# A reordered schedule around the feed-forward part, and the output written as one tile

## The chip, the cores and the metric

The kernel runs as the same program on the 8 cores of one Trainium2 chip; core n computes batch element n, and the cores exchange nothing. The metric is the device time in microseconds of the slowest core, as the median over runs. The span in a profile is the time from the first to the last instruction on one core; the profile of an execution shows the slowest core, here core 7, and the trace has the others as well.

## The reference

For each batch element `x` is 512 positions by 128 features. Everything is float32.

```python
xn = layernorm(x)                                   # over the 128 features
k, v = xn @ Wk, xn @ Wv                             # 512 x 1024: 16 heads of 64
pos   = real(cumsum(v * exp(i t f)) * exp(-i t f))  # f: a frequency for each channel
assoc = real(cumsum(v * conj(kk shifted by one position)) * kk)   # kk = exp(10 i k)
s = ((pos * gate0 + assoc * gate1) / sqrt(t + 1)) @ Wo            # back to 512 x 128
h = gelu((xn / rms(xn)) @ ternary(w_up).T)          # 512 x 512
g = silu((h / rms(h)) @ ternary(w_down).T)          # 512 x 128
out = x + s * g
```

`ternary(w)` is sign(w) where |w| is above half of the mean of |w|, and 0 elsewhere. Both `rms` are root mean squares over a row, with 1e-8 added.

## The kernel before, in words

**Layout.** Partition p holds the four neighbouring positions 4p to 4p+3 (R = 4), so `xt`, `gt`, `res` and the output bank `ps_out` are all [128, 4, 128]. The 1024 channels are eight chunks of 128 (c = 0 to 7), with channels on the partitions and the 512 positions along the row.

**Two streams of chunks.** Each engine has one program, written out by hand, with a loop over c; the order in it is the schedule, and semaphores alone tie the engines together. For a chunk of the associative part TensorE (PE) makes `keys(c)` and `values(c)` (three matmuls of 512 columns each, L682), ScalarE (ACT) rounds the phase (`whole`, L538) and takes sine and cosine (`key_trig`, L545 to L548), VectorE (DVE) subtracts the rounded turns (`fraction`, L327), multiplies (`bind_even` L359, `bind_odd` L367), scans (L374) and sums (`sum_odd`, L378), and GpSimd (POOL) multiplies back (`probe_assoc`, L264) and adds (`sum_probed`, L270). PE then projects with `wo` (`project_summed`, L712). `values(c)` waits until `bind_odd(c-1)` has read its bank. The position part runs beside it at the places in `POSITION_AT = ((0,), (1,), (2,), (3, 4), (5,), (6, 7), (), ())`: `value_sums(p)` on PE (L682 with `xpd`), `outer_scaled(p)` on ACT (L554), `chunk_weights(p)`, `bind_pos(p)`, `scan_pos(p)` on DVE (L337 to L353), `turn_back(p)` (L252) and `y_sum(p)` (L258, L259) on POOL, and `project_parts(p)` on PE (L704), which also needs `part_weights(p)` from ACT (L561, four instructions for each p). `value_sums(p)` waits for the `chunk_weights(p-1)` that read its bank.

**The feed-forward part** is woven into that. ACT takes `sign(0)` and `sign(1)` (L573) at c = 2, DVE makes the ternary weights (`ternary`, L392) at c = 3 behind them, PE runs `up(0)` to `up(3)` (L743) at c = 3, and ACT `hidden(0)` to `hidden(3)` (Gelu, L577), which scale by `q`, the reciprocal of the input's rms that POOL makes at the start (L282). PE transposes the hidden tiles (`h_back(r)`, four transposes each, L752) at the end of c = 4, ACT copies them out (`copy_h`, L586), and PE multiplies them with the down weights (`down`, 32 matmuls, L759) at the end of c = 5, behind `project_lags` (nine matmuls, L734). For rms(h) ACT sums the squares (`squares(r)`, L582), divides (L657, it raises `s_hms`), POOL takes the root (L320, behind both positions of c = 5), ACT adds the epsilon and DVE inverts. Two banks serve all of it in turn (`ps_ff`), hence the waits on `s_gelu` and `s_hT` in `h_back`:

```python
                if r < 2:
                    pe.wait_ge(s_gelu, r + 3)
                else:
                    pe.wait_ge(s_hT, r - 1)
```

**The end.** After c = 7 PE waits for ACT's copy of the position products (`s_copied`, the copy is L666, itself waiting for `project_parts(7)`), adds them in with 16 matmuls (`spread`, L766), and projects the last chunk and the sums of chunk 6 (24 matmuls, L712). Then DVE gates and adds the input in two halves, even and odd positions (L505, L507, 256 columns each), and SyncE (SP) stores each half (L230, 128 KB, rows of 512 bytes).

GpSimd's start is also in the change: `input_rms()` issues the power for `q` between `k_low(0)` and `k_low(1)`; `k_low` and `v_low` (L237, L241) make the low parts of the split weights.

Of the kernel before, what the change touches and what calls it, by code (L numbers as in the profile page):

```python
# [88 lines left out]
def build(nc, x, params, w_k, w_v, w_v_t, w_o, w_up_t, w_down_t, out):  # L89
    ctx = ExitStack()  # L90
    with ctx:
# [123 lines left out]
        def _(sp):  # L215
# [10 lines left out]

            out_t = out.rearrange("(p a e) j -> p e a j", a=2, e=2)
            for e in (EVEN, ODD):
                sp.wait_ge(s_fin, e + 1)
                sp.dma_start(out_t[:, e, :, :], parity(res[:, :, :], e)).then_inc(s_store, 16)  # L230
            sp.wait_ge(s_store, 32)

        @block.gpsimd
        def _(pool):
# [37 lines left out]
            def input_rms():  # L272

                nc.gpsimd.tensor_tensor(sd, var, half, ALU.pow).then_inc(s_q, 1)
                pool.wait_ge(s_rstd, 1)
                pool.wait_ge(s_q, 1)
                nc.gpsimd.tensor_tensor(rms, sd, rstd, ALU.mult).then_inc(s_q, 1)
                pool.wait_ge(s_q, 2)
                nc.gpsimd.tensor_tensor(rms, rms, rms_eps, ALU.add).then_inc(s_q, 1)
                k_low(0)  # L280
                pool.wait_ge(s_q, 3)
                nc.gpsimd.tensor_tensor(q, rms, neg_one, ALU.pow).then_inc(s_q, 1)  # L282

# [15 lines left out]
            nc.gpsimd.tensor_tensor(rstd, var_eps, neg_half, ALU.pow).then_inc(s_rstd, 1)  # L299
            input_rms()  # L300
            k_low(1)
            v_low(0)
# [5 lines left out]
            for c in range(CB - 1):  # L308
                probe_assoc(c)
                sum_probed(c)  # L310
                for p in POSITION_AT[c]:
                    turn_back(p)
                    y_sum(p)
                if c == 0:
                    k_low(2)
                if c == 1:
                    v_low(2)
                if c == 5:
                    pool.wait_ge(s_hms, 1)
                    nc.gpsimd.tensor_tensor(h_rms[:, 1, :], h_rms[:, 0, :], half, ALU.pow).then_inc(s_hroot, 1)  # L320

        @block.vector
        def _(dve):
# [179 lines left out]
            dve.wait_ge(s_out, 1)  # L503
            for e in (EVEN, ODD):
                nc.vector.tensor_tensor(parity(res[:, :, :], e), parity(ps_out, e), parity(gt[:, :, :], e), ALU.mult).then_inc(s_res, 1)  # L505
                dve.wait_ge(s_res, e + 1)
                nc.vector.tensor_tensor(parity(res[:, :, :], e), parity(res[:, :, :], e), parity(xt[:, :, :], e), ALU.add).then_inc(s_fin, 1)  # L507

        @block.scalar
        def _(act):  # L510
# [63 lines left out]

            def hidden(r):
                act.wait_ge(s_up, r + 1)
                nc.scalar.activation(h[:, r, :], ps_ff[r % 2], ACT.Gelu, scale=q[:, r:r + 1]).then_inc(s_gelu, 1)  # L577
# [40 lines left out]
            for c in range(CB):  # L618
# [15 lines left out]
                if c == 2:  # L634
                    part_weights(3)
                    part_weights(4)
                    rotor_abs(2)
                    rotor_trig(2)
                    sign(0)
                    sign(1)  # L640
                if c == 3:
                    hidden(0)
                    hidden(1)
                    outer_scaled(POSITION_AT[3][1])
                    hidden(2)
                    outer_scaled(POSITION_AT[4][0])
                    hidden(3)
                    nc.scalar.activation(warm[:, :], warm[:, :], ACT.Silu)
                if c == 4:
                    for r in range(R):  # L650
                        copy_h(r)
                    squares(0)
                if c == 5:
                    for r in range(1, R):
                        squares(r)
                    act.wait_ge(s_hss, R)
                    nc.scalar.mul(h_rms[:, 0, :], h_sum[:, :], 1.0 / FF).then_inc(s_hms, 1)  # L657
                if c + 1 < CB and c != 3 and POSITION_AT[c + 1]:
                    outer_scaled(POSITION_AT[c + 1][0])
                if c + 1 in (1, 2, 5, 6, 7):  # L660
                    part_weights(c + 1)
                if c == 6:
                    act.wait_ge(s_hroot, 1)
# [6 lines left out]
        def _(pe):  # L670
# [75 lines left out]
            def h_back(r):  # L746
                if r < 2:
                    pe.wait_ge(s_gelu, r + 3)
                else:
                    pe.wait_ge(s_hT, r - 1)  # L750
                for f in range(FB):
# [40 lines left out]
            for c in range(CB):  # L792
# [13 lines left out]
                if c == 3:  # L806
                    up(0)
                    up(1)
                if c:
                    for p in POSITION_AT[c - 1]:  # L810
                        project_parts(p)
                for p in POSITION_AT[c][1:]:
                    value_sums(p)
# [4 lines left out]
                if c == 0:  # L818
                    lag_products(1).then_inc(s_lag, 1)
                if c == 3:  # L820
                    up(3)
                if c == 4:
                    for r in range(R):
                        h_back(r)
                if c == 5:
                    project_lags()
                    down()
# [34 lines left out]
```

## Time and profile before

| | |
|---|---|
| median of 3 runs | 80.87 us (80.05 to 80.87) |
| the profiled execution | 80.65 us |
| its span, slowest core (7) | 78.9 us |
| spans of the 8 cores | 77.3 to 78.9 us |
| PE busy | 62.6 us (79%) |
| DVE busy | 61.9 us (78%) |
| POOL busy | 60.7 us (77%) |
| ACT busy | 54.7 us (69%) |

The 1.75 us between the profiled execution's time and its span lie around the program. No engine is busy for more than four fifths of the span, so the order of the waits decides, and the granted clock of TensorE differs from core to core.

### The profile page before, as it was taken

The page shows a single profiled execution, that of the slowest core. Times are in us where ns is not written, and L with a number is a line of the kernel's source. Part 1 is how long each engine was busy: PE and PEld are TensorE (multiplying, and loading weights), DVE is VectorE, ACT ScalarE, POOL GpSimd, SP SyncE. Part 2 cuts the span into 40 slices and gives each one's busy share as a digit, 9 for nine tenths or more (in the row PEclk, how much of TensorE's full clock was granted, in tenths as well). Part 3 has the DMA queues.
Part 4 walks back from the last instruction along what each step waited for, and adds up shares of the span by engine and source line. Part 5 has one row for each costly group of instructions (what it writes and reads, how often), then busy time and mean ns, then how long its engine had stood idle before and what let it go on. Part 6 is the DMA issues. An engine that isn't in the chain of part 4 may idle for free.

```text
span 78.9 us, 1127 instructions; the slowest of 8 cores (77.3 to 78.9 us)
## 1 busy us (share of the span) xinstructions
PE 62.6 (79%) x303; PEld 47.1 (60%) x303; DVE 61.9 (78%) x139; ACT 54.7 (69%) x136; POOL 60.7 (77%) x69
## 2 busy tenths in 40 slices
PE   3999795599996867945999359998929999969800
PEld 1335572375653746914985227986918999769700
DVE  2199677999999989896889999899366799992160
ACT  3306787299998599999999579605897996094000
POOL 6738986995999999999709988999895869990000
PEclk9999999999999999999579995699999999999998
DMA  1368999400000000000000000000000000000004
GB/s 15 127 158 249 249 245 298 127 3 0 0 4 0 0 4 8 0 0 0 0 0 0 0 0 4 0 0 0 0 0 8 0 4 0 0 0 0 0 10 123
DMA packets 4166, 3.23 MB, mean 41 GB/s; under 512 B 320, under 2 KB 3392, under 8 KB 4160
## 3 DMA queue, kind: packets, MB, share of 16 engines
q1 hardware_dynamic: 4016, 3.15, 14.3%
q8 instruction: 2, 0.03, 0.2%
q14 instruction: 4, 0.03, 0.2%
q10 hardware_dynamic: 144, 0.02, 0.2%
HBM read 2.90 MB, written 0.26 MB: 40 GB/s over the span
## 4 chain that ended last, share of the span: by engine, by line
PE 39%; ACT 21%; DVE 20%; POOL 9%; issue 7%; DVEq 0%; ACTq 0%
PE psum L682 8%; PE psum L673 8%; PE psum L712 7%; ACT w_part L561 6%; PE psum L704 6%; PE psum L759 5%; POOL assoc L264 3%; DVE assoc L374 3%; PE psum L766 3%; DVE turn_r L327 2%; ACT turn_n L538 2%; DVE psum L367 2%; DVE assoc L378 2%; POOL assoc L270 2%; ACT trig L548 2%
## 5 line engine op out<-in xcount | busy, mean ns | idle before, releaser
L264 POOL TENSOR_TENSOR assoc<-assoc,trig 128x1024 f32<-128x1024 f32 x7 | 16.6, 2375 | 3.3 <-DVE assoc L378 3.3
L252 POOL TENSOR_TENSOR turned<-pos_s,rot 128x512 f32<-128x512 f32 x8 | 10.2, 1280 | 2.3 <-DVE pos_s L353 1.8
L712 PEld LDWEIGHTS psum<-wo,assoc 128*128 128x128 f32 x64 | 10.1, 227 | 0.7
L374 DVE TENSOR_TENSOR_SCAN assoc<-psum,assoc 128x255 f32<-128x255 f32 x16 | 10.1, 672 | 0.0
L561 ACT ACTIVATE w_part<-wo,coef 128x128 f32<-128x128 f32 x32 | 10.0, 400 | 0.0
L712 PE MATMUL psum<-wo,assoc 128*128 128x128 f32 x64 | 10.0, 310 | 0.0
L270 POOL TENSOR_TENSOR assoc<-assoc 128x512 f32<-128x512 f32 x7 | 9.3, 1333 | 0.6
L704 PE MATMUL psum<-w_part,y 128*128 128x256 f32 x32 | 8.0, 384 | 1.4 <-ACT w_part L561 1.4
L337 DVE SCALAR_TENSOR_TENSOR psum<-psum,rot,outer 128x128 f32<-128x128 f32 x16 | 4.9, 355 | 4.1 <-ACT outer L554 3.0
L682 PE MATMUL psum<-xnT_hi,wv_hi 128*128 128x512 f32 x8 | 4.2, 523 | 3.9 <-DVE psum L367 3.9
L673 PE MATMUL psum<-warm_pe 128*128 128x512 bf16 x16 | 6.2, 574 | 1.2 <-DVE warm_pe L427 1.2
L704 PEld LDWEIGHTS psum<-w_part,y 128*128 128x128 f32 x32 | 5.7, 190 | 2.2 <-issue 1.6
L538 ACT ACTIVATE turn_n<-psum 128x512 int32<-128x512 f32 x8 | 4.7, 590 | 3.2 <-PE psum L682 3.2
L367 DVE SCALAR_TENSOR_TENSOR psum<-psum,par,trig 128x512 f32<-128x512 f32 x8 | 6.0, 754 | 0.5
L359 DVE SCALAR_TENSOR_TENSOR assoc<-psum,par,trig 128x510 f32<-128x510 f32 x8 | 5.9, 741 | 0.5 <-ACT trig L548 0.5
L327 DVE SCALAR_TENSOR_TENSOR turn_r<-psum,turn_n 128x512 f32<-128x512 f32 x8 | 5.5, 682 | 1.1 <-ACT turn_n L538 1.1
L245 POOL TENSOR_TENSOR w_lag<-wo,coef 128x1536 f32<-128x1536 f32 x2 | 5.5, 2764 | 1.0 <-DVE coef L400 1.0
L554 ACT ACTIVATE outer<-psum,rot 128x128 f32<-128x128 f32 x16 | 5.0, 367 | 1.8 <-PE psum L682 1.8
L682 PE MATMUL psum<-xpd_hi,wv_hi 128*128 128x512 f32 x8 | 4.5, 562 | 1.6 <-DVE psum L337 1.2
L378 DVE TENSOR_TENSOR assoc<-psum,assoc 128x512 f32<-128x512 f32 x8 | 5.5, 690 | 0.2
L726 PE MATMUL psum<-w_lag,wvt 128*128 128x384 f32 x16 | 5.5, 485 | 0.0
L682 PE MATMUL psum<-xnT_hi,wk_hi 128*128 128x512 f32 x8 | 3.8, 480 | 1.9 <-DVE turn_r L327 1.4
(129 smaller groups left out, 165.4 us busy)
## 6 DMA issues: line engine op xcount, KB each, us to landing
wk_in<-w_k_dram SPq DMA_DIRECT2D x2, 256.0 KB, 5.9
wv_in<-w_v_dram SPq DMA_DIRECT2D x2, 256.0 KB, 4.9
wo<-w_o_dram SPq DMA_DIRECT2D x1, 512.0 KB, 6.8
wvt<-w_v_t_dram SPq DMA_DIRECT2D x1, 512.0 KB, 8.4
xt<-x_dram SPq DMA_DIRECT2D x1, 256.0 KB, 2.8
wu_in<-w_up_t_dram SPq DMA_DIRECT2D x1, 256.0 KB, 6.5
wd_in<-w_down_t_dram SPq DMA_DIRECT2D x1, 256.0 KB, 6.8
out_dram<-res SPq DMA_DIRECT2D x2, 128.0 KB, 2.2
```

The costliest lines, as they stand in the source:

```text
L252: nc.gpsimd.tensor_tensor(turned[:, :, :, :], pos_s[:, c % 2, :, :].unsqueeze(2).broadcast_to((P, 2, 2, NL)), chunk_rotors(c).unsqueeze(1) ...
L264: nc.gpsimd.tensor_tensor(rows, rows, trig[:, c % NT, :, :], ALU.mult).then_inc(s_aprobe, 1)
L270: nc.gpsimd.tensor_tensor(rows[:, COS, :], rows[:, COS, :], rows[:, SIN, :], ALU.add).then_inc(s_asummed, 1)
L327: nc.vector.scalar_tensor_tensor(turn_r[:, c % 2, :], ps_k, TURNS, turn_n[:, c % 2, :], ALU.mult, ALU.subtract).then_inc(s_r, 1)
L367: nc.vector.scalar_tensor_tensor(ps_assoc, ps_v[:, L:T].unsqueeze(1).broadcast_to((P, 2, L)), gate_assoc[:, c:c + 1], trig[:, c % NT, :, 0 ...
L374: nc.vector.tensor_tensor_scan(row, ps_assoc[:, j, 0:L - 1], row, 0.0, ALU.add, ALU.add).then_inc(s_ascan, 1)
L378: nc.vector.tensor_tensor(assoc[:, c % NP, :, ODD, :], ps_assoc, assoc[:, c % NP, :, EVEN, :], ALU.add).then_inc(s_asum, 1)
L561: nc.scalar.mul(w_part[:, c, n, :], wo[:, c, :], coef[:, c, n:n + 1]).then_inc(s_wpart, 1)
L673: nc.tensor.matmul(ps_k, warm_pe[:, 0:P], warm_pe[:, :], start=True, stop=True)
L682: last = nc.tensor.matmul(out, w[w_part][:, c * P:(c + 1) * P], data[x_part][:, :], start=(n == 0), stop=(n == 2))
L704: last = nc.tensor.matmul(ps_parts[:, side * 2 * DM:(side + 1) * 2 * DM], y[:, c % NY, side, :], w_part[:, c, 2 * side:2 * side + 2, :].re ...
L712: last_product = nc.tensor.matmul(ps_out[:, 2 * a + e, :], rows[:, j, :].rearrange("p (l a) -> p a l", a=2)[:, a, :], wo[:, c, :], start=( ...
```

## The change

The two halves of the end become one multiplication, one addition and one store. Besides that, several steps move. On POOL the power for `q` moves from the start to c = 2 and the power for rms(h) moves ahead of the positions of c = 5. On ACT `part_weights(4)` moves from c = 2 into c = 3, `part_weights(5)` to `(7)` move, `copy_h(0)` moves into c = 3, and the squares move; `hidden(0)` gets a wait for `q`. On PE `project_lags` moves from c = 5 to c = 2, `h_back(0)` to c = 3, the other `h_back` to before and behind `project_parts`, and `down` from the end of c = 5 to the end of c = 4.

```diff
@@ sync
-            out_t = out.rearrange("(p a e) j -> p e a j", a=2, e=2)
-            for e in (EVEN, ODD):
-                sp.wait_ge(s_fin, e + 1)
-                sp.dma_start(out_t[:, e, :, :], parity(res[:, :, :], e)).then_inc(s_store, 16)
-            sp.wait_ge(s_store, 32)
+            sp.wait_ge(s_fin, 1)
+            sp.dma_start(out.rearrange("(p r) j -> p (r j)", r=R), res[:, :, :].rearrange("p r j -> p (r j)")).then_inc(s_store, 16)
+            sp.wait_ge(s_store, 16)
@@ gpsimd, input_rms
-                k_low(0)
-                pool.wait_ge(s_q, 3)
-                nc.gpsimd.tensor_tensor(q, rms, neg_one, ALU.pow).then_inc(s_q, 1)
@@ gpsimd
             input_rms()
+            k_low(0)
             k_low(1)
...
             for c in range(CB - 1):
                 probe_assoc(c)
                 sum_probed(c)
+                if c == 5:
+                    pool.wait_ge(s_hms, 1)
+                    nc.gpsimd.tensor_tensor(h_rms[:, 1, :], h_rms[:, 0, :], half, ALU.pow).then_inc(s_hroot, 1)
                 for p in POSITION_AT[c]:
                     turn_back(p)
                     y_sum(p)
...
-                if c == 5:
-                    pool.wait_ge(s_hms, 1)
-                    nc.gpsimd.tensor_tensor(h_rms[:, 1, :], h_rms[:, 0, :], half, ALU.pow).then_inc(s_hroot, 1)
+                if c == 2:
+                    pool.wait_ge(s_q, 3)
+                    nc.gpsimd.tensor_tensor(q, rms, neg_one, ALU.pow).then_inc(s_q, 1)
@@ vector, the end
-            for e in (EVEN, ODD):
-                nc.vector.tensor_tensor(parity(res[:, :, :], e), parity(ps_out, e), parity(gt[:, :, :], e), ALU.mult).then_inc(s_res, 1)
-                dve.wait_ge(s_res, e + 1)
-                nc.vector.tensor_tensor(parity(res[:, :, :], e), parity(res[:, :, :], e), parity(xt[:, :, :], e), ALU.add).then_inc(s_fin, 1)
+            nc.vector.tensor_tensor(res[:, :, :], ps_out, gt[:, :, :], ALU.mult).then_inc(s_res, 1)
+            dve.wait_ge(s_res, 1)
+            nc.vector.tensor_tensor(res[:, :, :], res[:, :, :], xt[:, :, :], ALU.add).then_inc(s_fin, 1)
@@ scalar
             def hidden(r):
+                if r == 0:
+                    act.wait_ge(s_q, 4)
...
                 if c == 2:
                     part_weights(3)
-                    part_weights(4)
                     rotor_abs(2)
                     rotor_trig(2)
                     sign(0)
...
                     outer_scaled(POSITION_AT[3][1])
                     hidden(2)
+                    part_weights(4)
                     outer_scaled(POSITION_AT[4][0])
                     hidden(3)
+                    copy_h(0)
                     nc.scalar.activation(warm[:, :], warm[:, :], ACT.Silu)
                 if c == 4:
-                    for r in range(R):
+                    for r in range(1, R):
                         copy_h(r)
-                    squares(0)
+                    part_weights(5)
                 if c == 5:
-                    for r in range(1, R):
+                    for r in range(2, R):
                         squares(r)
                     act.wait_ge(s_hss, R)
                     nc.scalar.mul(h_rms[:, 0, :], h_sum[:, :], 1.0 / FF).then_inc(s_hms, 1)
+                    part_weights(6)
                 if c + 1 < CB and c != 3 and POSITION_AT[c + 1]:
                     outer_scaled(POSITION_AT[c + 1][0])
-                if c + 1 in (1, 2, 5, 6, 7):
+                if c < 2:
                     part_weights(c + 1)
+                if c == 4:
+                    squares(0)
+                    squares(1)
+                if c == 5:
+                    part_weights(7)
@@ tensor
             def h_back(r):
-                if r < 2:
-                    pe.wait_ge(s_gelu, r + 3)
-                else:
-                    pe.wait_ge(s_hT, r - 1)
+                pe.wait_ge(s_gelu, min(r + 3, R))
+                need(pe, s_hT, r - 1)
...
+                if c == 4:
+                    h_back(1)
                 if c:
                     for p in POSITION_AT[c - 1]:
                         project_parts(p)
+                if c == 4:
+                    h_back(2)
+                    h_back(3)
                 for p in POSITION_AT[c][1:]:
                     value_sums(p)
...
+                if c == 2:
+                    project_lags()
                 if c == 3:
                     up(3)
+                    h_back(0)
                 if c == 4:
-                    for r in range(R):
-                        h_back(r)
-                if c == 5:
-                    project_lags()
                     down()
```

## Rows read from the trace of the kernel before

**Rows 1.** Spans and mean granted clock of two cores, from the view of all cores

```profile
core 2: 77.3 us, clock 0.994
...
core 7: 78.9 us, clock 0.952
```

**Rows 2.** The chain that ended last on core 7: start, length, what (us)

```profile
62.10 3.57 PE psum L759 x32
```

**Rows 3.** Timeline, core 7, DVE and POOL: start, length, instruction, idle before it

```profile
11.06 1.02 DVE L425 SCALAR_TENSOR_TENSOR trig<-turn_r 128x512 f32<-128x512 f32 x1
...
10.10 1.44 POOL L241 TENSOR_TENSOR wv_lo<-wv_in,wv_hi 128x128 fp32r<-128x128 f32 x2
```

**Rows 4.** The same for core 2, near the end

```profile
68.93 1.05 DVE L500 TENSOR_TENSOR assoc<-assoc,trig 128x512 f32<-128x512 f32 x1
...
67.73 1.69 POOL L270 TENSOR_TENSOR assoc<-assoc 128x512 f32<-128x512 f32 x1
```

**Rows 5.** Timeline, core 2, ACT and DVE, 33 to 39 us

```profile
33.54 2.45 ACT L561 ACTIVATE w_part<-wo,coef 128x128 f32<-128x128 f32 x8
...
36.15 0.68 DVE L327 SCALAR_TENSOR_TENSOR turn_r<-psum,turn_n 128x512 f32<-128x512 f32 x1
37.81 0.75 DVE L392 SCALAR_TENSOR_TENSOR wu<-h,wthr,psum 128x512 fp32r<-128x512 f32 x1 [0.99 <-ACT psum L573]
```

**Rows 6.** Timeline, core 2, PE from 47 us

```profile
47.13 0.50 PE L682 MATMUL psum<-xnT_hi,wv_hi 128*128 128x512 f32 x1 [0.88 <-DVE psum L367]
...
48.62 1.10 PE L712 MATMUL psum<-wo,assoc 128*128 128x128 f32 x8
49.55 1.89 PE L704 MATMUL psum<-w_part,y 128*128 128x256 f32 x8
51.09 0.58 PE L682 MATMUL psum<-xpd_hi,wv_hi 128*128 128x512 f32 x1
...
51.97 1.04 PE L752 MATMUL psum<-signed,h 128*128 128x128 f32 x8
...
60.32 3.73 PE L759 MATMUL psum<-wd,hT 128*128 128x128 f32 x32
63.80 0.48 PE L682 MATMUL psum<-xnT_hi,wv_hi 128*128 128x512 f32 x1
...
65.52 1.89 PE L704 MATMUL psum<-w_part,y 128*128 128x256 f32 x8
```

**Rows 7.** Timeline, core 2, ACT around the sums of squares

```profile
59.28 0.62 ACT L554 ACTIVATE outer<-psum,rot 128x128 f32<-128x128 f32 x2 [0.41 <-PE psum L682]
...
62.17 0.20 ACT L657 ACTIVATE h_rms<-h_sum 128x4 f32<-128x4 f32 x1
```

**Rows 8.** Timeline, core 2, POOL: two positions in a row, and the root

```profile
44.88 1.29 POOL L252 TENSOR_TENSOR turned<-pos_s,rot 128x512 f32<-128x512 f32 x1
...
47.60 1.29 POOL L252 TENSOR_TENSOR turned<-pos_s,rot 128x512 f32<-128x512 f32 x1 [0.49 <-POOL y L259]
...
64.29 1.03 POOL L320 TENSOR_TENSOR h_rms<-h_rms,small 128x4 f32<-128x4 f32 x1
```

**Rows 9.** Stretches: busy times, granted clock, DMA; cores 7, 7 and 2

```profile
44.00:47.00 3.00, 1.42 (x5) 0.87 (x5) 2.70 (x8) 1.66 (x4) 2.92 (x4) 1.00 0.00 0
47.50:50.80 3.30, 3.30 (x12) 2.79 (x11) 3.06 (x7) 3.10 (x6) 3.08 (x4) 0.50 0.01 2
...
47.50:50.80 3.30, 3.30 (x20) 2.97 (x19) 3.06 (x7) 3.07 (x6) 3.12 (x4) 1.00 0.01 2
```

**Rows 10.** The end: a group of the page, core 2's L505, two DMA issues

```profile
L378 DVE TENSOR_TENSOR assoc<-psum,assoc 128x512 f32<-128x512 f32 x8 | 5.5, 690 | 0.2
...
73.07 0.42 DVE L505 TENSOR_TENSOR res<-psum,gt 128x256 f32<-128x256 f32 x1 [3.09 <-PE psum L712]
...
xt<-x_dram SPq DMA_DIRECT2D x1, 256.0 KB, 2.8
...
out_dram<-res SPq DMA_DIRECT2D x2, 128.0 KB, 2.2
```

## The prediction

> **What bounds the kernel now.** I read the view of all cores first. Core 2 ran at a granted clock of 0.994 and took 77.3 us, core 7 at 0.952 and took 78.9 us [rows 1]. The 1.6 us between them is clock alone, as their timelines agree to 0.04 us until about 47 us. So I work on core 2, and put the clock back at the end. Next, the chain that ended last: in its last third it runs through TensorE (PE), and the 32 matmuls of `down` are one uninterrupted 3.57 us of it [rows 2]. They stand directly in front of `values(7)` and of everything that ends the kernel. The timelines say what each step waits for, and every term below is a difference of two starts in them.
>
> **The start of POOL.** The power for `q` leaves the start, so `v_low(1)` ends 1 us earlier. That matters through DVE's L425, which takes 1.02 us for 512 columns, while other 512-column operations take 0.69 us [rows 3, 10]. It ends 0.54 us after POOL's L241 ends (11.54 to 12.08) [rows 3]. L500 does the same: 1.05 us, ending 0.56 us after POOL's sum, which itself took 1.69 us [rows 4]. Both read two SBUF tiles. I take it that L425 stands until POOL is done, and that it gains 1.02 - 0.69 = 0.33 us. The bounds are 0 (the length is its own) and 0.33. It starts the path of `key_trig(0)`, so all that follows is early by as much.
> The Trainium skill ("SBUF — State Buffer", Who interferes with whom) says that a VectorE instruction with two SBUF inputs and a GpSimd instruction that reads SBUF lock each other out for a whole instruction. By that rule the gain is the 0.33 us, by mere sharing of the port it would be less. The rows speak for the lock.
>
> **ACT at c = 2.** Four of the eight `part_weights` instructions go from in front of `sign(0)`: 2.45 / 2 = 1.2 us [rows 5]. DVE's `ternary(0)` started at 37.81 after 0.99 us of waiting for `sign` [rows 5]. The saving cannot exceed that wait: behind L327 it can start at 36.15 + 0.63 = 36.78, so 1.03 us are gained (bounds 0.9 and 1.03), and L327 is late next. The power for `q`, now at c = 2, fills an idle stretch of POOL, and ACT waits for it only after a table load that ends later: nothing. Without that cover it would cost its 1.03 us [rows 8]. `project_lags` at c = 2 falls into PE's wait for `bind_odd(3)`: nothing, and were the cover gone at most the 1.2 us that its nine matmuls take. `part_weights(4)` at its new place fits into ACT's wait for `value_sums(5)`.
> So `values(5)` starts at 47.13 - 0.33 - 1.03 = 45.77 [rows 6].
>
> **PE from `values(5)` to `value_sums(7)`, in the new order.** From [rows 6]: `values(5)` and `keys(7)` 48.62 - 47.13 = 1.49; `project_summed(3)` 0.93; `h_back(1)` 1.04 / 2, less overlap, 0.47; `project_parts(3)` and `(4)` 51.09 - 49.55 = 1.54; `h_back(2)` and `(3)` 0.95; `value_sums(6)` 0.88. The sum is 6.26, so `down` can start at 52.03. `copy_h(3)` is done at about 51.8, so this wait ends just before PE gets there. `down` takes 63.80 - 60.32 = 3.48, to 55.51. Only then come `values(6)` (half of 1.49, 0.75), `project_summed(4)` 0.93, `project_parts(5)` 0.77 and `value_sums(7)` 0.88 and a tail of 0.16. It ends at 59.00. That is hardly earlier than before, when ACT's `outer_scaled(7)`, which waits for it, started at 59.28 [rows 7]. The matmuls of `down` went out of the place before `values(7)`, but into the place before `values(6)`. What was won ahead of them is spent.
>
> **The wait on `s_hms`.** The divided sum of squares needs `squares(2)` and `(3)`, which ACT runs behind `outer_scaled(7)`. Before, L657 started 62.17 - 59.28 = 2.89 us after L554, with three squares between [rows 7]. With two it is 2.89 - 0.80 = 2.09: from 59.04 to 61.13, result at 61.33. Before, POOL took the root last, at 64.29, and did not stand for it. Now the root is ahead of `turn_back(6)`, and queued behind it on POOL are both positions of c = 5, `probe_assoc(6)` and `sum_probed(6)`. PE waits for `y(7)`, ACT's copy for PE, `spread` for the copy. POOL: root from 61.39 to 62.42 (1.03); `turn_back(6)` at 62.42; `turn_back(7)` one position later, 47.60 - 44.88 = 2.72, at 65.14; `y(7)` after 2.72 - 0.49 = 2.23, at 67.37 [rows 8]. Before, `y(7)` was there by 64.3.
>
> **From `y(7)` to the last matmul.** `project_parts(7)` starts at 67.42 and ends 0.77 + 0.35 later, at 68.54 (0.35 is 1.89 - 1.54, the tail of the group). Before, both parts ended at 65.52 + 1.89 = 67.41 [rows 6]. So the copy, `spread` and the 24 last matmuls come 1.13 us later than on core 2 before. The root no longer stands between `y(7)` and `probe_assoc(6)`, but that sum is needed only behind `spread`, and hides.
>
> **The end.** Two pairs of 0.42 us become one of 0.69 each. From the first start to the last end it was 1.67 us, now 0.69 + 0.04 + 0.69 = 1.42: 0.25 us less (bounds 0.1 and 0.3). One issue goes, but it was beside the second pair. The store of 256 KB waits for all of it. Stores of 128 KB landed in 2.2 us, the load of 256 KB into the same layout took 2.8 [rows 10]. I take 0.3 us more, the middle, between -0.1 (longer rows) and +0.6.
>
> Sum for an undisturbed core: 77.3 + 1.13 - 0.25 + 0.3 = 78.5 us.
>
> **The clock.** On core 7 PE was busy for 1.42 of 3.00 us from 44 us, at full clock, and then ran at 1.2 GHz (0.50) from 47.5 to 50.8 us, where it got 12 instructions through against core 2's 20 at 2.4 GHz [rows 9]. That is 8 / 20 of 3.3 us, 1.3 us lost. In the new order PE has, between 59.0 and 67.4 us, only `values(7)`, `project_summed(5)` and `project_parts(6)`: 2.45 us of work in 8.4 us, far thinner than 1.42 in 3.00. The 40 matmuls that end the kernel follow it directly, and before they never ran at half clock. I expect 1.2 us there on the slowest core (bounds 0 and 2.5). Against it, the stretches before 47 us are filled better than they were.
> The Trainium skill ("TensorE: Matmul & The Clock Gate", HAM oscillation) warns of exactly this: a wait long enough lets the clock fall back, and the next burst starts at half rate. A schedule judged by its waits alone would come out at 78.5; with the rule the end pays too.
>
> Slowest core: 78.5 + 1.2 = 79.7. With the 1.75 us around the span (80.65 - 78.9), **81.4 us**. The profiled execution is 0.22 us under the median of the runs shown, 80.87, so this is some 0.7% slower than the median, less than the 1% that a measurement of this kernel can tell from no change.
>
> **Rivals.**
> *A, the end keeps its clock* (0.17). For it: three matmul groups do stand in the gap, and core 2 went through a stretch as thin as core 7's without falling. Span 78.5, time 80.2.
> *B, slower: the clock falls in the dense run too* (0.17). The place is `values(5)` to `down` (45.8 to 52.0), where PE has no slack, after the two waits around `value_sums(5)`; core 7 fell there [rows 9]. The price is 1.3 us through `down`, on top of the forecast: 82.7. It decides once more than about 0.3 us of low clock falls there on the slowest core. Against it, `h_back(0)` now fills one of the two waits.
> *C, faster: POOL's root does not stand in the way* (0.19), because `value_sums(7)` comes well before 59 us or the squares are through earlier. Then `y(7)` keeps its old distance from `outer_scaled(7)`, 64.29 - 59.28 = 5.0, and is there at 64.1. The last product on DVE (L500), which ended 10.7 us after `outer_scaled(7)` (69.98 - 59.28), ends at 69.8, its eight matmuls and the final product follow at 70.9 instead of 73.07, and the span is 77.3 - 2.2 + 0.05 = 75.2. With a fall of the clock 1.2 more: 78.2. The code speaks against it, as `down` and the wait are in program order. It is also where an error of mine in the long sum would show.
> *D, the order changes nothing and the end alone counts*: 80.7; it lies within the others.
>
> **How the numbers follow.** Forecast 0.47, with its own range of 80.9 to 82.0, A 0.17, B 0.17, C 0.19. Within 1% of 80.87 is 80.06 to 81.68: the forecast gives 0.27 of its 0.47 to it and 0.20 to slower, A 0.13 and 0.04 to faster, B 0.01 and 0.16 to slower, C 0.01 and 0.18 to faster. Faster 0.22, same 0.42, slower 0.36. For 8 in 10 the range goes up to B (82.8) and down past A (79.6), and leaves most of C out.
>
> **What would show it.** L425 near 0.7 us. `ternary(0)` waiting hardly at all. `down` from about 52 to 55.5 us on a core at full clock, and `values(6)` waiting behind it, not for DVE. POOL standing some 3 us between `sum_probed(5)` and the root, released by ACT's L657; `y(7)` at about 67.4. PE almost empty from 59 to 67 us, and a granted clock of 0.5 in some of the last 40 matmuls, on most cores. The store landing in 2.2 to 2.8 us. Wrong if the root does not wait, if `y(7)` comes before 66, or if the last 8 us of PE's work are at full clock on the slowest core.

## The result, and the profile after

| | before | after |
|---|---|---|
| median of 16 runs, both measured together | 80.85 us | 81.16 us |
| ratio (95% interval) | | 1.0093 (1.0056 to 1.013) |
| the profiled execution, its span | 80.65, 78.9 us | 81.54, 79.8 us |
| spans of the cores | 77.3 to 78.9 us | 77.7 to 79.8 us |
| PE, DVE, POOL, ACT busy | 62.6, 61.9, 60.7, 54.7 us | 63.0, 63.5, 61.1, 54.6 us |

Forecast were 81.4 us, some 0.7% slower, and a range of 79.6 to 82.8. The ratio's interval lies wholly above 1: the change costs a little. The medians count every execution and the ratio only the undisturbed ones, in which neither die ran slower than the other, so it is not their quotient. The lines of the changed file are a few off: L689 is the split product (L682 before), L711 `project_parts` (L704), L719 `project_assoc` (L712), L764 `down` (L759), L771 `spread` (L766), L262 to L257 POOL's steps, L309 the root.

Spans and mean granted clock of four cores of the changed kernel; they answer to [rows 1]:

```profile
core 0: 79.8 us, clock 0.950
core 1: 77.7 us, clock 0.975
...
core 3: 79.3 us, clock 0.957
core 4: 79.7 us, clock 0.951
```

Before, the three cores whose clock did not fall took 77.3 to 77.9 us, core 2 among them 77.3. Here the best one, core 1, takes 77.7, and even it has a mean clock of 0.975. The chain of work that ended last on core 0 (start, length, what), which answers to [rows 2]; its first line here is `value_sums(5)`:

```profile
44.36 1.55 PE psum L689 x3
...
53.90 3.84 PE psum L764 x32
57.74 0.69 PE psum L689 x3
...
60.97 0.02 ACT outer L552
...
64.67 1.41 PE psum L689 x3
...
67.78 2.33 PE psum L711 x8
```

`down` (3.84 us, L764) now stands in front of `values(6)` (57.74), and from there the chain goes to ACT's `outer_scaled(7)` (60.97), to DVE and back to PE for `values(7)` at 64.67. It does not pass POOL's root.

**Core 1 step by step.** PE, ACT and POOL, the same steps as in [rows 6], [rows 7] and [rows 8] (timeline: start, length, instruction, idle before it):

```profile
45.65 0.50 PE L689 MATMUL psum<-xnT_hi,wv_hi 128*128 128x512 f32 x1 [0.44 <-DVE psum L366]
...
52.00 3.84 PE L764 MATMUL psum<-wd,hT 128*128 128x128 f32 x32
55.59 0.48 PE L689 MATMUL psum<-xnT_hi,wv_hi 128*128 128x512 f32 x1
...
62.77 0.50 PE L689 MATMUL psum<-xnT_hi,wv_hi 128*128 128x512 f32 x1 [3.74 <-DVE psum L366]
...
65.26 2.93 PE L711 MATMUL psum<-w_part,y 128*128 128x256 f32 x8
68.86 2.05 PE L771 MATMUL psum<-parts,signed 128*128 128x128 f32 x16 [0.68 <-ACT parts L673]
```

```profile
59.07 0.62 ACT L552 ACTIVATE outer<-psum,rot 128x128 f32<-128x128 f32 x2 [2.46 <-PE psum L689]
...
61.14 0.20 ACT L658 ACTIVATE h_rms<-h_sum 128x4 f32<-128x4 f32 x1
```

```profile
61.43 1.02 POOL L309 TENSOR_TENSOR h_rms<-h_rms,small 128x4 f32<-128x4 f32 x1 [3.27 <-ACT h_rms L658]
62.42 1.28 POOL L250 TENSOR_TENSOR turned<-pos_s,rot 128x512 f32<-128x512 f32 x1
...
64.79 1.27 POOL L250 TENSOR_TENSOR turned<-pos_s,rot 128x512 f32<-128x512 f32 x1
...
66.55 0.46 POOL L257 TENSOR_TENSOR y<-turned 128x128 f32<-128x128 f32 x1
```

| step | predicted, full clock | core 1 |
|---|---|---|
| `values(5)` starts | 45.77 | 45.65 |
| `down` starts | 52.03 | 52.00 |
| `outer_scaled(7)` on ACT | 59.04 | 59.07 |
| the mean square, L658 | 61.13 | 61.14 |
| root on POOL | 61.39 | 61.43 |
| `turn_back(6)`, `turn_back(7)` | 62.42, 65.14 | 62.42, 64.79 |
| `y(7)` ends | 67.37 | 67.01 |
| final product | 74.20 | 73.85 |

POOL stood for 3.27 us for the root, ACT for 2.46 us for `value_sums(7)`, and PE for 3.74 us ahead of `values(7)`. One wait feeds the next: POOL waits for ACT's squares, ACT for PE's `value_sums(7)`, and PE ran that late because its own `down` (3.84 us) stood in front; behind it, PE waits for DVE's `bind_odd(6)`, which follows from the same late sums.

**The end** (core 1's timeline, and the store on the page):

```profile
73.85 0.69 DVE L503 TENSOR_TENSOR res<-psum,gt 128x512 f32<-128x512 f32 x1 [2.31 <-PE psum L719]
74.58 0.69 DVE L505 TENSOR_TENSOR res<-res,xt 128x512 f32<-128x512 f32 x1
```

```profile
out_dram<-res SPq DMA_DIRECT2D x1, 256.0 KB, 2.2
```

Two instructions of 0.69 us, 1.42 us from first start to last end. The store of 256 KB lands in 2.2 us, as long as one of 128 KB took [rows 10].

**The clock.** Three stretches of core 0: busy times of PE, PEld, DVE, ACT, POOL, then the granted clock:

```profile
44.50:47.90 3.40, 3.40 (x11) 2.71 (x12) 3.23 (x8) 2.17 (x7) 2.85 (x4) 0.50 0.01 2
65.00:68.40 3.40, 3.40 (x13) 3.03 (x12) 3.37 (x7) 0.69 (x4) 3.10 (x5) 0.50 0.00 0
70.70:75.70 5.00, 4.88 (x40) 4.69 (x40) 2.72 (x3) 2.22 (x9) 2.12 (x2) 1.00 0.00 0
```

Half clock (1.2 GHz) from 44.5 to 47.9 us, as on cores 4 and 7, and again from 65.0 to 68.4 us. Every core has a stretch of this second kind, beginning between 62.5 and 65.3 us. But all 40 matmuls of `spread` and the last projections (70.7 to 75.7 us) ran at 2.4 GHz. So they did on every other core: the latest of these stretches ended at 69.3 us (core 3), and `spread` began there at 70.47.

### The profile page after: what moved, and what is told of

Same layout as the page of the kernel before. It is cut to its first block, busy times and chain, and to the rows that moved or that the text cites. A ratio compares the mean times of both kernels' runs of the same rounds, so it can differ in the third digit from the quotient of the medians.

```text
span 79.8 us, 1127 instructions; the slowest of 8 cores (77.7 to 79.8 us)
## 1 busy us (share of the span) xinstructions
PE 63.0 (79%) x303; PEld 46.9 (59%) x303; DVE 63.5 (80%) x137; ACT 54.6 (68%) x136; POOL 61.1 (77%) x69
## 4 chain that ended last, share of the span: by engine, by line
PE 36%; DVE 27%; DMA 9%; POOL 9%; issue 8%; ACT 6%; DVEq 1%
PE psum L689 11%; PE psum L719 8%; PE psum L711 6%; DMA wk_in<-w_k_dram 6%; PE psum L764 5%; DVE assoc L373 4%; DVE turn_r L326 4%; DMA xt<-x_dram 4%; POOL assoc L262 3%; DVE psum L366 3%; PE psum L757 3%; DVE assoc L377 3%; PE psum L771 3%; DVE psum L336 2%; POOL assoc L268 2%
## 5 line engine op out<-in xcount | busy, mean ns | idle before, releaser
L262 POOL TENSOR_TENSOR assoc<-assoc,trig 128x1024 f32<-128x1024 f32 x7 | 16.6, 2375 | 1.2 <-DVE assoc L377 1.2
L719 PEld LDWEIGHTS psum<-wo,assoc 128*128 128x128 f32 x64 | 9.4, 213 | 0.5
L719 PE MATMUL psum<-wo,assoc 128*128 128x128 f32 x64 | 9.4, 298 | 0.0
L689 PE MATMUL psum<-xnT_hi,wv_hi 128*128 128x512 f32 x8 | 4.5, 558 | 5.5 <-DVE psum L366 5.5
L711 PE MATMUL psum<-w_part,y 128*128 128x256 f32 x32 | 8.6, 399 | 0.0
L711 PEld LDWEIGHTS psum<-w_part,y 128*128 128x128 f32 x32 | 6.0, 204 | 1.0 <-POOL y L257 0.4
L326 DVE SCALAR_TENSOR_TENSOR turn_r<-psum,turn_n 128x512 f32<-128x512 f32 x8 | 5.4, 681 | 1.1 <-ACT turn_n L536 1.1
L689 PE MATMUL psum<-xpd_hi,wv_hi 128*128 128x512 f32 x8 | 4.6, 575 | 1.9 <-DVE psum L336 1.5
L689 PEld LDWEIGHTS psum<-xnT_hi,wv_hi 128*128 128x128 f32 x8 | 1.7, 207 | 6.9 <-DVE psum L366 6.6
```

What stands on the lines that cost most here:

```text
L262: nc.gpsimd.tensor_tensor(rows, rows, trig[:, c % NT, :, :], ALU.mult).then_inc(s_aprobe, 1)
L326: nc.vector.scalar_tensor_tensor(turn_r[:, c % 2, :], ps_k, TURNS, turn_n[:, c % 2, :], ALU.mult, ALU.subtract).then_inc(s_r, 1)
L689: last = nc.tensor.matmul(out, w[w_part][:, c * P:(c + 1) * P], data[x_part][:, :], start=(n == 0), stop=(n == 2))
L711: last = nc.tensor.matmul(ps_parts[:, side * 2 * DM:(side + 1) * 2 * DM], y[:, c % NY, side, :], w_part[:, c, 2 * side:2 * side + 2, :].re ...
L719: last_product = nc.tensor.matmul(ps_out[:, 2 * a + e, :], rows[:, j, :].rearrange("p (l a) -> p a l", a=2)[:, a, :], wo[:, c, :], start=( ...
```

## The experiments

Ratios are to the kernel before, run on the same chip. The changed kernel was not measured beside the experiments; its ratio is 1.0093, and what an edit gains over it is the difference of two ratios. In the traces of e1 to e4 and of e10 to e12 the granted clock of every core was 0.81 for 6 to 15 us somewhere between 20 and 42 us; the stretches read below lie outside. First the experiments that undo one part.

**e1_root_late.** In POOL's loop of the changed kernel:

```diff
+                for p in POSITION_AT[c]:
+                    turn_back(p)
+                    y_sum(p)
                 if c == 5:
                     pool.wait_ge(s_hms, 1)
                     nc.gpsimd.tensor_tensor(h_rms[:, 1, :], h_rms[:, 0, :], half, ALU.pow).then_inc(s_hroot, 1)
-                for p in POSITION_AT[c]:
-                    turn_back(p)
-                    y_sum(p)
```

> The changed kernel with one thing undone: POOL takes the root for rms(h) behind both positions of c = 5 again. Theory W (the wait on s_hms holds y(7), and y(7) holds the end): POOL goes on at once behind sum_probed(5), y(7) comes at its old distance of about 5 us from outer_scaled(7), 64.1 us instead of 67.0 on a core whose clock does not fall before 60 us, the final product starts some 2 us earlier, and the time falls by 1.5 to 2.5 us against the changed kernel, to 78.7 to 79.8 (ratio to the kernel before 0.97 to 0.985). Rival P (PE's own order with down in front of values(6), and the clock, set the end, and the root merely fills a wait): y(7) moves but the end does not, 81.2 +- 0.4.

Measured: 81.18 us, ratio 1.0039 (1.0003 to 1.0075). This interval overlaps that of the changed kernel: a gain of some tenths of a microsecond is possible, the forecast 1.5 is not, and rival P is what came. Theory W falls, as far as it says that `y(7)` alone holds the end. POOL's last `y(7)` and PE, core 6:

```profile
63.91 0.45 POOL L257 TENSOR_TENSOR y<-turned 128x128 f32<-128x128 f32 x1
```

```profile
63.01 0.50 PE L689 MATMUL psum<-xnT_hi,wv_hi 128*128 128x512 f32 x1 [3.74 <-DVE psum L366]
...
65.33 2.93 PE L711 MATMUL psum<-w_part,y 128*128 128x256 f32 x8
68.94 2.05 PE L771 MATMUL psum<-parts,signed 128*128 128x128 f32 x16 [0.68 <-ACT parts L673]
```

`y(7)` is there at 64.36, as expected and 2.65 us earlier than on core 1 of the changed kernel. Yet `spread` (L771) starts at 68.94, against 68.86. PE starts `values(7)` at 63.01, behind its long wait, and is at half clock from 64.0 us: the eight matmuls of `project_parts` alone take from 65.33 to 68.26. So a second path, PE's own at half clock, ended at the same time as the first. Whether it was the half clock or the mere order of PE's work is settled by e10.

**e8_fill_late.** Fourteen matmuls of zeros in that wait of PE:

```diff
                 for p in POSITION_AT[c][1:]:
                     value_sums(p)
+                if c == 5:
+                    pe.wait_ge(s_r, CB)
+                    warm_up(14)
```

> The changed kernel with fourteen idle matmuls (zeros, 512 columns, into the keys' bank behind fraction(7)) after value_sums(7), where PE waits 3.7 us for bind_odd(6). The prediction priced a fall of the clock behind 59 us at 1.2 us for the last 40 matmuls. The trace of the changed kernel shows the half clock at 62.5 to 69 us, over before these matmuls start on most cores, on work that waits for y(7) anyway. So now: the half clock at 62 to 66 us goes, and the time does not, 81.2 +- 0.4. By the prediction's reason it would fall by about 1 us, to 80.2.

Measured: 81.44 us, ratio 1.0018 (0.9966 to 1.007), as expected and again not to be told from the changed kernel. No core was at half clock between 50 us and the end of PE's work. Core 1:

```profile
62.98 0.51 PE L689 MATMUL psum<-xnT_hi,wv_hi 128*128 128x512 f32 x1 [0.70 <-DVE psum L366]
...
67.29 1.13 PE L711 MATMUL psum<-w_part,y 128*128 128x256 f32 x4 [1.23 <-POOL y L257]
69.10 2.05 PE L771 MATMUL psum<-parts,signed 128*128 128x128 f32 x16 [0.68 <-ACT parts L673]
```

`values(7)` runs at 2.4 GHz, and then `project_parts(7)` waits 1.23 us for POOL's `y(7)`; `spread` starts at 69.10. The second path was taken away, the first one held.

**e10_root_late_fill_late.** Both of these edits at once.

> Root late, down still early, plus the fourteen idle matmuls in PE's 3.7 us wait for bind_odd(6). Each of the two alone gained nothing. Theory of two parallel paths: with the root early y(7) holds project_parts(7) until 67.1 us; with the root late y(7) is there at 64.4, but values(7), project_summed(5) and project_parts(6) and (7) run from 63 us at half clock and end at 68.3, no earlier. With both taken away they end at about 66.5 and the time falls by 1.3 to 2 us, to 79.2 to 80.0 (ratio 0.98 to 0.99). Rival (the clock does not matter there, something else holds the end): 81.2 +- 0.4.

Measured: 79.07 us, ratio 0.9783 (0.9748 to 0.9819). PE on core 6:

```profile
59.13 3.20 PE L680 MATMUL psum<-warm_pe 128*128 128x512 bf16 x14
63.02 0.50 PE L689 MATMUL psum<-xnT_hi,wv_hi 128*128 128x512 f32 x1 [0.70 <-DVE psum L366]
...
64.76 1.89 PE L711 MATMUL psum<-w_part,y 128*128 128x256 f32 x8
67.33 2.05 PE L771 MATMUL psum<-parts,signed 128*128 128x128 f32 x16 [0.68 <-ACT parts L673]
```

`values(7)` starts at 63.02 as in e1, but `project_parts` takes 64.76 to 66.65, and `spread` starts at 67.33 instead of 68.94. By the ratios, e1 and e8 alone gained 0.4 and 0.6 us over the changed kernel, both within the noise, and the two together 2.5 us. That is the mark of two parallel paths of nearly one length, and it prices both: with the root late, the filled wait is worth 2.1 us (e1 to e10), and with the wait filled, the late root is worth 1.9 us (e8 to e10). The changed kernel pays about once for the two.

**e2_down_late.** `down()` stands at the end of c = 5 again:

```diff
-                if c == 4:
+                if c == 5:
                     down()
```

> The changed kernel with one other thing undone: down() stands at the end of c = 5 again, behind value_sums(7). Theory W: value_sums(7) ends at 56 to 57 instead of 59 us, so outer_scaled(7), the squares and s_hms come 2 us earlier, POOL waits under 1 us for the root, y(7) comes at about 65, the time is 1.5 to 2.5 us under the changed kernel: 78.7 to 79.8. The place of down and the place of the root are then two halves of one cause. Rival P2 (down costs its 3.5 us wherever it stands): the time stays at 81.2 +- 0.4, as values(7) and what follows are late again.

Measured: 79.56 us, ratio 0.9803 (0.9739 to 0.9867), 2.3 us under the changed kernel by the ratios. Theory W holds for this one. But the cores differ: 75.3 to 75.8 us on five of them, 77.1 to 78.0 on three. `project_parts(7)` and `spread` on core 4 (77.9 us) and on core 7 (75.3 us):

```profile
65.54 1.13 PE L711 MATMUL psum<-w_part,y 128*128 128x256 f32 x4 [1.23 <-POOL y L257]
67.34 3.60 PE L771 MATMUL psum<-parts,signed 128*128 128x128 f32 x16 [0.68 <-ACT parts L673]
```

```profile
64.61 1.13 PE L711 MATMUL psum<-w_part,y 128*128 128x256 f32 x4 [1.22 <-POOL y L257]
66.42 2.05 PE L771 MATMUL psum<-parts,signed 128*128 128x128 f32 x16 [0.67 <-ACT parts L673]
```

On both PE waits 1.2 us for `y(7)`. On core 4 the clock is half from 67.2 to 70.6 us, and the 16 matmuls of `spread` take 3.60 instead of 2.05 us. Here the fall that I had forecast for the last 40 matmuls does come, and costs 1.55 us; core 4 was 0.93 us behind already when `project_parts(7)` began.

**e3_both_late.** Root and `down` both late, all else of the change kept.

> Both undone at once: the root behind the positions and down at the end of c = 5, all the rest of the change kept. Theory W: the two do not add, as either frees the same wait; y(7) at about 64, and what is late next is DVE's last products or PE. 78.0 to 79.5, under each of the two alone by at most 1 us. Rival: they add, 77 or less. If it stays at 81, none of the moves ahead of 46 us has a value of its own.

Measured: 76.70 us, ratio 0.9485 (0.9435 to 0.9535). The rival's 77 or less is what came, but the two do not simply add either: by the ratios they gained 0.4 and 2.3 us alone and 4.9 us together. `y(7)` on POOL and PE, core 2:

```profile
62.94 0.46 POOL L257 TENSOR_TENSOR y<-turned 128x128 f32<-128x128 f32 x1
```

```profile
56.67 3.73 PE L764 MATMUL psum<-wd,hT 128*128 128x128 f32 x32
61.02 0.50 PE L689 MATMUL psum<-xnT_hi,wv_hi 128*128 128x512 f32 x1 [0.62 <-DVE psum L366]
...
62.77 1.89 PE L711 MATMUL psum<-w_part,y 128*128 128x256 f32 x8
65.33 2.05 PE L771 MATMUL psum<-parts,signed 128*128 128x128 f32 x16 [0.68 <-ACT parts L673]
```

`down` lies in PE's wait for `bind_odd(6)` and fills it, so no core has half clock between 50 us and the end of PE's work. `values(7)` waits 0.62 us instead of 3.74, `y(7)` is there at 63.39, `project_parts` runs through at full clock, `spread` starts at 65.33. With only one of the two undone, the other path still held the end: PE at half clock in e1, `y(7)` in e2. My expectation missed that the filled wait also keeps the clock.

The same run tells what the rest of the change is worth: without its two harmful moves it is 4.1 us faster than the kernel before. The end gives 0.3 us of that (e4), the start 0.2 to 0.7 (e6), `part_weights(4)` up to 1.0 (e5). The other 2 us or more lie in moves that no run made alone: `project_lags`, the four `h_back`, `copy_h(0)`, the squares and the other `part_weights`.

**e12_before_down_early.** The kernel before, with `down()` alone moved.

```diff
                 if c == 4:
                     for r in range(R):
                         h_back(r)
+                    down()
                 if c == 5:
                     project_lags()
-                    down()
```

> The kernel before with down() alone moved, from the end of c = 5 to the end of c = 4, behind the four h_back. Theory: copy_h(3) is done at 54.5 us only, so down holds values(6) by 3.5 to 4 us, value_sums(7) ends at 61.5 instead of 59.2, y(7) at about 66.6, and PE's wait ahead of values(7) brings the half clock: 81.5 to 82.9 (ratio 1.01 to 1.025). The cost of the moved down is then there without the early root. Rival (down is free in either place, as it only trades one gap for another): 80.8 +- 0.4.

Measured: 84.5 us in the median of four runs, 82.96 at the lowest, against 80.79 before, with no interval. Even the lowest is at the upper end of what was expected. PE and ACT, core 3 (span 80.1 us, with half clock from 45.2 to 48.6 us):

```profile
55.82 3.84 PE L759 MATMUL psum<-wd,hT 128*128 128x128 f32 x32 [0.68 <-ACT hT L586]
59.42 0.48 PE L682 MATMUL psum<-xnT_hi,wv_hi 128*128 128x512 f32 x1
```

```profile
62.89 0.62 ACT L554 ACTIVATE outer<-psum,rot 128x128 f32<-128x128 f32 x2 [3.26 <-PE psum L682]
```

`down` waits 0.68 us for `copy_h(3)`, holds `values(6)` until 59.42, and ACT's `outer_scaled(7)` stands 3.26 us, to 62.89 instead of 59.28 [rows 7]. The lowest time is 2.2 us above the kernel before: the early `down` costs some 2 us in the old order too, without the early root. How much more it costs the other three runs stays open.

**e5_part_move_only.** The kernel before with one ACT step moved.

```diff
                     part_weights(3)
-                    part_weights(4)
...
                     hidden(2)
+                    part_weights(4)
                     outer_scaled(POSITION_AT[4][0])
```

> The kernel before with one ACT move alone: part_weights(4) goes from c = 2 to behind hidden(2) at c = 3. My term: ternary(0) on DVE starts 1.03 us earlier behind fraction(5), and in this order nothing behind it spends the gain: values(5) at 46.1 instead of 47.1, 79.8 +- 0.5 (ratio 0.985 to 0.99). Rival: the gain is lost behind 47 us already in the old order (at the h_back stalls), ratio 0.995 to 1.0.

Measured: 80.7 us, ratio 0.9955 (0.9903 to 1.0008): inconclusive between theory and rival by time. By spans, the two cores whose clock did not fall took 76.3 and 76.5 us, against 77.3 for core 2 before [rows 1]: a gain of 0.8 to 1.0 us reaches the end there. On the other cores the clock was half for one or two stretches, and the slowest of them took 78.5 us against 78.9 before, also with two such stretches, so that less of the gain is seen there. That the clock alone hid it is not shown.

**e6_start_only.** The kernel before with the start alone changed.

```diff
-                k_low(0)
-                pool.wait_ge(s_q, 3)
-                nc.gpsimd.tensor_tensor(q, rms, neg_one, ALU.pow).then_inc(s_q, 1)
...
             input_rms()
+            k_low(0)
             k_low(1)
...
+                if c == 2:
+                    pool.wait_ge(s_q, 3)
+                    nc.gpsimd.tensor_tensor(q, rms, neg_one, ALU.pow).then_inc(s_q, 1)
...
             def hidden(r):
+                if r == 0:
+                    act.wait_ge(s_q, 4)
```

> The kernel before with the start alone changed: the power for q at c = 2, hidden(0) waits for it. My term in the prediction was 0.33 us through VectorE's |turns| instruction no longer held by POOL. The changed kernel's trace showed it at 1.00 to 1.02 us on six of eight cores and 0.80 on two, as k_low(1) now waits for ACT's copy and v_low(1) ends only about 0.4 us earlier. So now: 0 to 0.2 us, ratio 0.997 to 1.0. Rival: the whole 0.33, ratio 0.996 or less, with that instruction at 0.7 us.

Measured: 80.67 us, ratio 0.9917 (0.9869 to 0.9965), more than expected. VectorE's instruction took 0.78 to 0.81 us on five cores and 1.00 on three, not 0.7. The cores without a fall of the clock took 77.0 to 77.4 us, against 77.3 to 77.9 before. The trace of the step itself supports 0.2 to 0.3 us, not the 0.7 us that the ratio says. The rest stays open.

**e4_end_only.** The kernel before with the new end, the single store included.

```diff
-            for e in (EVEN, ODD):
-                nc.vector.tensor_tensor(parity(res[:, :, :], e), parity(ps_out, e), parity(gt[:, :, :], e), ALU.mult).then_inc(s_res, 1)
...
+            nc.vector.tensor_tensor(res[:, :, :], ps_out, gt[:, :, :], ALU.mult).then_inc(s_res, 1)
+            dve.wait_ge(s_res, 1)
+            nc.vector.tensor_tensor(res[:, :, :], res[:, :, :], xt[:, :, :], ALU.add).then_inc(s_fin, 1)
```

> The kernel before with the end alone changed: one multiplication, one addition, one store of 256 KB. My term: 0.25 us less on DVE, and a landing 0 to 0.3 us longer (the changed kernel shows 2.2 us, as before), so 80.6 +- 0.3 and a ratio of 0.995 to 1.0. Rival: the second issue or the second landing was on the path as well, then 0.5 us or more is gained, ratio under 0.994. The profile should show two instructions of 0.69 us and one store.

Measured: 80.46 us, ratio 0.9961 (0.9926 to 0.9997): 0.3 us faster, as the term for VectorE says (0.25), and the store landed in 2.1 us.

**e7_fill_mid.** The changed kernel with four idle matmuls at c = 3:

```diff
                 if c == 3:
                     up(2)
+                    pe.wait_ge(s_gelu, 2)
+                    warm_up(4, ps_ff[1])
```

> The changed kernel with four idle matmuls (of zeros, 512 columns, into the free feed-forward bank) between up(2) and value_sums(5), where PE waits 1.3 us; results as before. Theory: the clock's fall at 44 to 48 us, which holds values(5) to value_sums(7) up by 1.0 to 1.5 us on the cores that have it, is brought on by that wait; filled, no core shows a half clock between 43 and 48 us, the slowest core's span goes from 79.8 to about 78.7, the time to 80.0 to 80.6. Rival: the fall comes from elsewhere or costs nothing, 81.2 +- 0.4 and granted clocks of 0.5 in that stretch on some cores.

Measured: 80.95 us, ratio 1.0018 (0.9972 to 1.0063), inconclusive. The trace is clear on half of it: no core was at half clock between 43 and 48 us, where three of eight were. But the later stretch of half clock was still there on all eight, and `y(7)` still ended at 67.1 to 68.3 us, so neither path of the end was shortened.

**e11_fill_both.** Both fills, root early.

> The changed kernel with both fills, the mid one (4) and the late one (14), so that PE should keep its full clock from 40 us to the end; the root is early as in the changed kernel. If the clock costs the changed kernel its 1.2 us, as predicted for the slowest core, the spread between the cores' spans shrinks and the time is 79.7 to 80.3. If not, 81.0 +- 0.4: then the slowest core is made by its start (weights that land late), not by its clock.

Measured: 81.6 us, ratio 1.0062 (1.0039 to 1.0086), above both numbers of the expectation. The half clock between 40 and 69 us is gone on all cores and the time is not lower, as `y(7)` still holds the end. On core 7 (79.5 us) the clock was half from 69.6 to 73.0 us, in `spread`, behind its 1.22 us wait for `y(7)`: there the fill moved the fall instead of taking it away.

**e9_late_fill_mid.** e3 with the fill at c = 3.

> Root and down both late (the version of 76.7 us), plus the four idle matmuls between up(2) and value_sums(5). Theory: the half clock at 44 to 47.5 us, seen on three of eight cores of that version, goes; if it sets the slowest core, 76.0 to 76.4 us. Rival: the slowest core there is slow for its late start (its first weights land late), and the time stays at 76.7 +- 0.3.

Measured: 77.11 us, ratio 0.9519 (0.947 to 0.9567), no gain over e3's 0.9485, which is the rival's number. The rival's reason, the late start, is not shown by it: the profiled execution took 151.69 us, and nothing is read from its trace.

## Why the prediction came out as it did

**The start of POOL: too large.** I had `v_low(1)` end 1 us earlier and gave that 0.33 us. DVE's instruction and POOL's before it, core 1, and then DVE's on core 0; they answer to [rows 3]:

```profile
10.85 0.80 DVE L424 SCALAR_TENSOR_TENSOR trig<-turn_r 128x512 f32<-128x512 f32 x1
```

```profile
9.45 1.65 POOL L239 TENSOR_TENSOR wv_lo<-wv_in,wv_hi 128x128 fp32r<-128x128 f32 x2
```

```profile
11.65 1.02 DVE L424 SCALAR_TENSOR_TENSOR trig<-turn_r 128x512 f32<-128x512 f32 x1
```

POOL ends at 11.10 on core 1, only 0.4 us earlier, since `k_low(1)` now waits for ACT's copy of its weights. DVE's instruction takes 0.80 us there and 1.02 on core 0. That it stands until POOL is done is right: both end 0.54 to 0.55 us after POOL does (11.10 to 11.65; on core 0 from 12.13, its L239 running from 10.68 for 1.45 us, to 12.67). Before, the instruction took 1.02 to 1.17 us over the eight cores; now it takes 0.80 on two and 0.99 to 1.02 on six. Against the median before, 1.07, the gain is 0.27 us on two cores and 0.07 on the other six. Core 1 also started this instruction 0.14 us earlier than core 2 before (10.85 against 10.99), which is the core's own start and no gain of the change; so its times below owe about as much to that.

**ACT at c = 2: right.** Core 1, answering to [rows 5]:

```profile
35.74 0.68 DVE L326 SCALAR_TENSOR_TENSOR turn_r<-psum,turn_n 128x512 f32<-128x512 f32 x1
36.34 0.74 DVE L391 SCALAR_TENSOR_TENSOR wu<-h,wthr,psum 128x512 fp32r<-128x512 f32 x1
```

`ternary(0)` follows L326 by 0.60 us, before by 1.66: 1.06 us gained, 1.03 predicted.

**The long sum, `down` and the wait on `s_hms`: right**, each within 0.13 us up to the root, and e12, e2 and e3 show that the place of `down` costs about 2 us. The pair of positions on POOL was over-priced: 2.72 us has a wait of 0.49 us in it [rows 8], which did not come again (2.37 us).

**What the root costs: the place was right, the path to the end half right.** That `y(7)` comes at 67 us and `project_parts(7)` behind it was right on core 1. Rival C said that without that wait the kernel would take 75.2 us of span, or 78.2 with a fall of the clock. The wait was there, and e1, which takes it away, refutes C's price: `y(7)` came when C says, and next to nothing was gained. I had listed the thin stretch of PE under the clock alone, and had not followed it as a path of its own: `values(7)` held by `bind_odd(6)`, and then everything to `project_parts(7)` at half clock. This is the path of the chain on core 0, and e10 shows that both paths had to be shortened.

**The clock: the size right, the place wrong.** I charged 1.2 us to the last 40 matmuls and expected half clock in some of them on most cores. In the profiled execution they ran at full clock on all eight, as rival A said; of the last 8 us of PE's work on core 0 only the first 0.7 us were at half clock, before `spread`. The half clock did fall in the thin stretch, on all cores, but on cores 0 and 1 it was hidden: on both, `project_parts` ended 1.2 us after `y(7)`, as in e8 at full clock. Not on core 3, where it lasted from 62.5 to 69.3 us and `y(7)` was there at 67.62:

```profile
70.47 2.05 PE L771 MATMUL psum<-parts,signed 128*128 128x128 f32 x16 [0.68 <-ACT parts L673]
```

`spread` starts 2.85 us behind `y(7)` there, against 1.85 on core 1: 1.0 us for the clock. Yet the slowest core was another. Core 0 is 2.1 us behind core 1 for two other reasons. It was 1.03 us behind already at `value_sums(5)` (44.36 against 43.33), from the start: its first weights landed late, ACT's copy of them waiting until 8.11 us against 6.72 (first line core 0, second core 1), and DVE's instruction took 1.02 against 0.80 us.

```profile
8.11 0.30 ACT L527 CAST wk_hi<-wk_in 128x128 fp32r<-128x128 f32 x1 [1.32 <-DMA wk_in<-w_k_dram]
...
6.72 0.30 ACT L527 CAST wk_hi<-wk_in 128x128 fp32r<-128x128 f32 x1
```

Then it lost 0.87 us at half clock between there and `down` (9.54 us against 8.67), which is rival B's place. What remains is 0.2 us. The late start is no effect of the change: before, core 3 started the same instruction of DVE at 11.75 us, the others at 10.94 to 11.22. The Trainium skill's warning ("TensorE: Matmul & The Clock Gate", HAM oscillation) agrees with this trace as far as each late stretch of half clock began between 0.9 us before and 1.5 us behind the end of PE's long wait (3.74 us on cores 0 and 1); the fall at 44.5 us came behind a wait of only 1.29 us. Whether that costs anything depended on what else was late, as e1, e8 and e10 show.

**The end: half right.** The two instructions took 1.42 us as predicted, but the 0.3 us for a longer landing did not come. My two terms together made the end 0.05 us slower; e4 shows it 0.3 us faster.

So the total, 79.7 us of span, met 79.8 partly by errors that cancel: 0.35 us too much on POOL, 0.3 in the landing and about 0.3 of the clock (1.2 charged, 0.87 lost, and at another place) against 1.0 us of a late start that I had not looked for. The direction rests on the place of `down` and the wait for the root, which the runs bear out; that the number came within 0.1 us is luck.

## What to carry to other kernels

A step moved ahead to fill a wait can itself stand before the work that everything else waits for: follow the matmuls behind its new place, not the gap that it leaves. Undoing one of two suspected waits and seeing no gain does not clear it; undo both, as two paths of one length hide each other (by the ratios, root and half clock: 0.4 and 0.6 us, both within the noise, became 2.5; root and `down`: 0.4 and 2.3 became 4.9). And undo parts of a change that costs a little: here moves worth 4.1 us were hidden behind two that took back somewhat more. Read the granted clock next to each wait of TensorE, and the first landing next to the slowest core, before a microsecond between cores is put down to the schedule.

## What the runs showed of the hardware

- A core's clock could be half behind several short waits: before, on core 7, PE was busy 1.42 of 3.00 us, with no wait over 1.3 us, and the clock fell; on core 2, busy 1.43 of the same 3.00 us, it did not [rows 9]. Idle matmuls kept it at 2.4 GHz where they stood, on all cores (e7, e8); in e11 it then fell on one core of eight where PE next waited (1.22 us).
- 16 matmuls of 128 columns took 2.05 us at 2.4 GHz, and 3.60 us with the clock at 1.2 GHz for all but the last 0.3 us of it (e2).
- VectorE's instruction with two SBUF inputs stood until GpSimd's ended, and ended 0.54 to 0.56 us after it: 0.78 to 1.17 us, over the cores of three traces (before, changed, e6), where other instructions of 512 columns take 0.69. The product `last` (L478) near the end of the changed kernel took 2.47 us in the same way, beside GpSimd's product, and cost nothing, since `spread` was later.
- A store of 256 KB in rows of 2 KB landed in 2.0 to 2.3 us, one of 128 KB in rows of 512 bytes in 2.1 to 2.2.
